# Expert layer: the routing weights' product with the second bias as one stacked f16 product of 98 rows in place of a fp32 product

### What is the reference?

```python
weights, indices = _gate(xf, gw, gb)
cw = jnp.zeros((T, E), xf.dtype).at[jnp.arange(T)[:, None], indices].add(weights)

def body(y, p):
    w1e, b1e, w3e, b3e, w2e, b2e, we = p
    h = jax.nn.silu(xf @ w1e + b1e) * (xf @ w3e + b3e)
    return (y + we[:, None] * (h @ w2e + b2e), None)
y0 = jnp.zeros_like(xf)
y, _ = jax.lax.scan(body, y0, (w1, b1, w3, b3, w2, b2, cw.T))
z = jax.nn.silu(xf @ sw1 + sb1) * (xf @ sw3 + sb3) @ sw2 + sb2
return (y + z).reshape(shape)
```

### What does the change do?

The bias and the weights are split into f16 parts that lie under one another in the 128 rows of the array: rows 0 to 31 are high weights with high bias, 32 to 63 high weights with low bias, 64 to 95 low weights with high bias, and rows 96 and 97 are ones with the high and the low part of the shared bias. For this the bias is loaded three times, GpSimd writes the routing weights in three copies, and they are transposed in 96 columns in place of 32. ScalarE copies the transposed weights twice (fp32 for the store, f16 for the product), and VectorE subtracts to get the low rows. The bias is split once, at step (0, 2) of the attention: one copy on ScalarE, six operations on GpSimd. The first batch's transposes go to bank 7 in place of bank 5, and TensorE's waits around them change with it. The high and low hidden tiles share memory with two attention tiles.

```diff
+CW_COPIES = 3
+B2_LOADS = CW_COPIES + 1
+CW_W = CW_COPIES * EXPERTS
+B2_ROWS = CW_W + 2
...
-        h_hi, h_lo = sb("h_hi", [P, HBUFS, SEQ], F16), sb("h_lo", [P, HBUFS, SEQ], F16)
+        h_hi = side_hi[:, :].rearrange("p (u t) -> p u t", u=HBUFS)
+        h_lo = side_lo[:, :].rearrange("p (u t) -> p u t", u=HBUFS)
...
+        CW_NORM = BATCHES + 1
+        B2_AT = 0, 2
+        CW_LOW_AT_FIRST, CW_LOW_AT = (11, 15), (10, 14)
...
-            return bank[5] if b == 0 else bank[4]
+            return bank[7] if b == 0 else bank[4]
...
-            sp.dma_start(b2[:, :], b2_d).then_inc(b2_loaded, 16)
+            for copy in range(CW_COPIES):
+                sp.dma_start(b2[copy * EXPERTS:(copy + 1) * EXPERTS, :], b2_d[0:EXPERTS, :]).then_inc(b2_loaded, 16)
+            sp.dma_start(b2[CW_W:B2_ROWS, :], b2_d[EXPERTS:EXPERTS + 1, :].partition_broadcast(B2_ROWS - CW_W))\
+                .then_inc(b2_loaded, 16)
...
-                    pe.wait_ge(cwt_ready, b * PAIRS_B + pair)
+                    pe.wait_ge(cw_split_ready, b * PAIRS_B + pair)
...
-                    tr = nc.tensor.transpose(cols(cw_bank(b)[0:EXPERTS, :], i), cols(cw, i, EXPERTS), ident)
+                    tr = nc.tensor.transpose(cols(cw_bank(b)[0:CW_W, :], i), cols(cw, i, CW_W), ident)
...
                 if (c, r) == CW_AT:
-                    pe.wait_ge(o_t_ready, Tile(c, r, -3).n + 1)
+                    pe.wait_ge(logit_step, (CW_NORM - BATCHES) * 2 + 1)
...
-                if (c, r) == CW_AT:
-                    pe.wait_ge(cwt_ready, PAIRS_B)
...
                 if isinstance(c, int) and c == LAST_C:
+                    pe.wait_ge(cw_split_ready, PAIRS_B)
                     norm_transpose(LAST_NORM - 1)
...
-                pe.wait_ge(cwt_ready, (b + 1) * PAIRS_B)
-                nc.tensor.matmul(bank[6 + b % 2][:, :], b2[:, :], cw_t[:, b % 2, :], start=True, stop=False)
+                pe.wait_ge(cw_split_ready, (b + 1) * PAIRS_B)
+                nc.tensor.matmul(bank[6 + b % 2][:, :], b2_split[:, :], cw_split[:, b % 2, :], start=True, stop=False)
...
+                nc.scalar.activation(cols(cw_split[0:CW_W, b % 2, :], pair, PAIR * P), cw_bank(b)[0:CW_W, 0:PAIR * P],
+                                     ACT.Copy).then_inc(cw_hi_ready, 1)
...
+                nc.scalar.activation(cw_split[0:CW_W, 0, :], cw_bank(0)[0:CW_W, :], ACT.Copy).then_inc(cw_hi_ready, PAIRS_B)
+
+            def b2_high():
+                act.wait_ge(b2_loaded, 16 * B2_LOADS)
+                nc.scalar.activation(b2_hi[:, :], b2[:, :], ACT.Copy).then_inc(b2_hi_ready, 1)
 
             def step(c, r):
+                if (c, r) == B2_AT:
+                    b2_high()
...
+            def cw_low(b, pair, pairs=1):
+
+                lo = CW_W - EXPERTS
+                out = cols(cw_split[lo:CW_W, b % 2, :], pair, PAIR * P * pairs)
+                dve.wait_ge(cw_hi_ready, b * PAIRS_B + pair + pairs)
+                nc.vector.tensor_tensor(out, cw_bank(b)[lo:CW_W, 0:PAIR * P * pairs], out, ALU.subtract)\
+                    .then_inc(cw_split_ready, pairs)
...
+                if (c, r) == (LOOP_END, 1):
+                    cw_low(0, 0, PAIRS_B)
...
                         routes(q, r)
+                        for pair in range(PAIRS_B):
+                            if b + 1 < BATCHES and q * CHUNK + r == (CW_LOW_AT_FIRST if b == 0 else CW_LOW_AT)[pair]:
+                                cw_low(b + 1, pair)
...
-                nc.gpsimd.tensor_tensor(expert(cw), expert(kept_p), expert(e_left), ALU.subtract).then_inc(cw_ready, 1)
+                copies = cw[:, 0:nt * CW_W].rearrange("p (t c e) -> p t c e", t=nt, c=CW_COPIES)
+                by_tile = lambda t: expert(t).rearrange("p (t e) -> p t e", t=nt).unsqueeze(2)\
+                    .to_broadcast([P, nt, CW_COPIES, EXPERTS])
+                nc.gpsimd.tensor_tensor(copies, by_tile(kept_p), by_tile(e_left), ALU.subtract).then_inc(cw_ready, 1)
...
+            def b2_parts():
+
+                pool.wait_ge(b2_presets, 3)
+                nc.gpsimd.tensor_tensor(b2_low[:, :], b2_block[:, :], ident[0:B2_ROWS, B2_ROWS - 1:B2_ROWS], ALU.add)                    .then_inc(b2_side, 1)
+                pool.wait_ge(b2_side, 1)
+                nc.gpsimd.tensor_tensor(b2_high[:, :], b2_one[:, :], b2_low[:, :], ALU.subtract).then_inc(b2_side, 1)
+                whole, other = b2_high[:, :], b2_low[:, :]
+                wide = lambda c: c.to_broadcast([B2_ROWS, DIM])
+                pool.wait_ge(b2_hi_ready, 1)
+                nc.gpsimd.tensor_tensor(b2_lo[:, :], b2[:, :], b2_hi[:, :], ALU.subtract).then_inc(b2_step, 1)
+                pool.wait_ge(b2_side, 2)
+                nc.gpsimd.tensor_tensor(b2_hi_part[:, :], b2_hi[:, :], wide(whole), ALU.mult).then_inc(b2_step, 1)
+                pool.wait_ge(b2_step, 2)
+                nc.gpsimd.tensor_tensor(b2_lo[:, :], b2_lo[:, :], wide(other), ALU.mult).then_inc(b2_step, 1)
+                pool.wait_ge(b2_step, 3)
+                nc.gpsimd.tensor_tensor(b2_split[:, :], b2_hi_part[:, :], b2_lo[:, :], ALU.add).then_inc(b2_ready, 1)
...
             def step(c, r):
                 bound_side(Tile(c, r, 2))
+                if (c, r) == B2_AT:
+                    b2_parts()
```

More of the change, by code:

```diff
@@ L82, in program @@
         fb = sb("fb", [P, FB_W], F32)
-        b2 = sb("b2", [EXPERTS + 1, DIM], F32)
+        b2 = sb("b2", [B2_ROWS, DIM], F32)
         def a(name):
@@ L146, in program @@
         e_left = sb("e_left", [P, TE], F32)
-        cw = sb("cw", [P, TE], F32)
-        cw_t = sb("cw_t", [EXPERTS + 1, 2, SEQ], F32)
+        cw = sb("cw", [P, TPB * CW_W], F32)
+        cw_t = sb("cw_t", [EXPERTS, 2, SEQ], F32)
+        cw_split = sb("cw_split", [B2_ROWS, 2, SEQ], F16)
+        b2_hi, b2_lo = sb("b2_hi", [B2_ROWS, DIM], F16), sb("b2_lo", [B2_ROWS, DIM], F16)
+        b2_hi_part, b2_split = sb("b2_hi_part", [B2_ROWS, DIM], F16), sb("b2_split", [B2_ROWS, DIM], F16)
+        b2_block, b2_one = sb("b2_block", [B2_ROWS, 1], F32), sb("b2_one", [B2_ROWS, 1], F32)
+        b2_low, b2_high = sb("b2_low", [B2_ROWS, 1], F32), sb("b2_high", [B2_ROWS, 1], F32)
         cw_all = sb("cw_all", [P, UNITS - 1, SEQ], F32)
@@ L205, in program @@
             sem("cwt_psum"), sem("cwt_ready"), sem("cw_stored"), sem("cw_spread"), sem("first_cw_spread"))
+        b2_presets, b2_side = sem("b2_presets"), sem("b2_side")
+        cw_hi_ready, cw_split_ready, b2_hi_ready, b2_step, b2_ready = (
+            sem("cw_hi_ready"), sem("cw_split_ready"), sem("b2_hi_ready"), sem("b2_step"), sem("b2_ready"))
         up_psum, gate_psum, silu_ready, u_ready, v_ready, h_hi_ready, h_lo_ready, h_used = (
@@ L702, in _ @@
                 up(0, j, j)
-            pe.wait_ge(b2_loaded, 16)
+            pe.wait_ge(b2_ready, 1)
             for b in range(BATCHES):
@@ L1005, in _ @@
             nc.vector.memset(g_score[:, :], -1.0).then_inc(presets, 1)
-            nc.vector.memset(cw_t[EXPERTS:EXPERTS + 1, :, :], 1.0).then_inc(presets, 1)
+            nc.vector.memset(cw_split[CW_W:B2_ROWS, :, :], 1.0).then_inc(presets, 1)
+            nc.vector.memset(b2_one[:, :], 1.0).then_inc(b2_presets, 1)
+            nc.vector.memset(b2_block[:, :], 0.0).then_inc(b2_presets, 1)
+            dve.wait_ge(b2_presets, 2)
+            nc.vector.memset(b2_block[EXPERTS:2 * EXPERTS, :], 1.0).then_inc(b2_presets, 1)
             nc.vector.memset(bo_pick[:, :], 0.0).then_inc(pick_cleared, 1)
```

### What does the profiler show before the change?

One profiled execution on the slowest core, in us unless ns is written; L12 is line 12 of the kernel. 1 busy time (PEld: TensorE's weight loads), 2 busy tenths in 40 slices (PEclk: granted clock), 3 DMA queues, 4 the chain that ended last, 5 costly groups with the idle time before them and its releaser, 6 DMA issues.

```text
span 233.4 us, 4136 instructions
## 1 busy us (share of the span) xinstructions
PE 211.5 (91%) x1123; PEld 110.5 (47%) x1123; DVE 182.5 (78%) x477; ACT 149.5 (64%) x275; POOL 152.8 (65%) x205
## 2 busy tenths in 40 slices
PE   6559489999888899999999999999999999999983
PEld 1323356677566654445443454443454444444431
DVE  4869868999999948899974989776789876568771
ACT  3384568776475577677678666665566766666661
POOL 1749998995765409988653876655676655555561
PEclk9997999999999999999999999999999999999999
DMA  5994000000000358654055586265584365575301
GB/s 177 327 425 197 1 4 1 0 3 0 0 4 0 74 120 180 150 122 92 0 134 122 118 180 142 43 147 105 120 180 145 81 139 122 112 180 157 113 1 46
DMA packets 12160, 24.89 MB, mean 107 GB/s; under 512 B 1099, under 2 KB 2028, under 8 KB 12140
## 3 DMA queue, kind: packets, MB, share of 16 engines
q1 hardware_dynamic: 12140, 24.66, 42.0%
HBM read 23.34 MB, written 1.31 MB: 106 GB/s over the span
## 4 chain that ended last, share of the span: by engine, by line
PE 53%; POOL 4%; DVE 4%; ACT 4%; issue 3%; POOLq 0%; DVEq 0%; ACTq 0%
PE bank L463 17%; PE bank L464 16%; PE bank L465 16%; POOL h_lo L1534 2%; PE bank L712 1%; PE bank L572 1%; POOL w_lo L1450 1%; DVE bank L1294 1%; DVE prob_t L1303 1%; PE bank L698 1%; ACT L913 1%; ACT h_hi L932 1%; ACT prob_t L834 1%; DVE smax L1163 0%; PE bank L600 0%
## 5 line engine op out<-in xcount | busy, mean ns | idle before, releaser
L1534 POOL TENSOR_TENSOR h_lo<-prob_t,h_hi 128x512 f16<-128x512 f32 x67 | 77.6, 1159 | 45.1 <-ACT h_hi L932 43.4
L1294 DVE SCALAR_TENSOR_TENSOR bank<-bank,fb,score 128x512 f32<-128x512 f32 x63 | 47.6, 755 | 20.6 <-PE bank L465 13.6
L924 ACT ACTIVATE score<-bank,fb 128x512 f32<-128x512 f32 x68 | 46.5, 684 | 19.0 <-PE bank L465 17.0
L932 ACT ACTIVATE h_hi<-prob_t 128x512 f16<-128x512 f32 x67 | 42.2, 629 | 22.0 <-DVE prob_t L1303 21.5
L463 PE MATMUL bank<-xt_hi,w_hi 128*128 128x512 f16 x136 | 51.6, 379 | 0.3 <-ACT score L924 0.3
L464 PE MATMUL bank<-xt_lo,w_hi 128*128 128x512 f16 x136 | 51.5, 379 | 0.0
L465 PE MATMUL bank<-xt_hi,w_lo 128*128 128x512 f16 x136 | 51.5, 379 | 0.0
L1303 DVE TENSOR_TENSOR prob_t<-bank,cw_all 128x512 f32<-128x512 f32 x63 | 43.6, 692 | 6.5
L463 PE MATMUL bank<-h_hi,w_hi 128*128 128x512 f16 (+1 forms) x69 | 26.0, 377 | 1.7 <-POOL h_lo L1534 1.4
L465 PE MATMUL bank<-h_hi,w_lo 128*128 128x512 f16 (+1 forms) x69 | 25.9, 376 | 0.0
L464 PE MATMUL bank<-h_lo,w_hi 128*128 128x512 f16 (+1 forms) x69 | 25.9, 376 | 0.0
(11 more groups left out here) (143 smaller groups left out, 337.8 us busy)
## 6 DMA issues: line engine op xcount, KB each, us to landing
cw_all<-cw_scratch SPq DMA_DIRECT2D x30, 512.0 KB, 6.5
w_raw<-w_in SPq DMA_DIRECT2D x3, 960.0 KB, 10.3
x<-x_in SPq DMA_DIRECT2D x4, 256.0 KB, 6.5
fside<-fside_in SPq DMA_DIRECT2D x1, 768.0 KB, 7.6
cw_all<-cw_scratch SPq DMA_DIRECT2D x2, 384.0 KB, 5.5
y_out<-x SPq DMA_DIRECT2D x3, 256.0 KB, 7.0
att<-att_in SPq DMA_DIRECT2D x1, 512.0 KB, 5.0
w_raw<-w_in SPq DMA_DIRECT2D x3, 128.0 KB, 6.9
```

The source lines that it names most:

```text
L924: nc.scalar.activation(silu[:, par, :], bank[2 * par][:, :], ACT.Silu, bias=cols(fb, FB_B1 + j, 1)).then_inc(silu_ready, 1)
L932: nc.scalar.activation(h_hi[:, (b + r) % HBUFS, :], h_v[:, (b + r) % 2, :], ACT.Copy).then_inc(h_hi_ready, 1)
L1294: nc.vector.scalar_tensor_tensor(h_u[:, :], h_u[:, :], cols(fb, FB_B3 + j, 1), silu[:, par, :], ALU.add, ALU.mult).then_inc(u_ready, 1)
L1534: nc.gpsimd.tensor_tensor(h_lo[:, at, :], h_v[:, (b + r) % 2, :], h_hi[:, at, :], ALU.subtract)\
```

### How fast was the old version?

| | |
|---|---|
| time, median of 3 runs | 237.89 us (235.88 to 240.01) |
| profiled execution | 235.27 us, span 233.4 us |
| PE busy | 211.5 us (91%) |
| DVE busy | 182.5 us (78%) |
| POOL busy | 152.8 us (65%) |
| ACT busy | 149.5 us (64%) |
| the 8 passes of the fp32 bias product (line 712) | 589 to 693 ns each as recorded |

### Did it help?

Run time went up by 2.2%.

The change made the kernel slower: 241.81 us (median of 4 runs, 240.62 to 242.04) against 236.88 us (4 runs, 234.86 to 240.01), a ratio of 1.0217 with a 95% interval of 1.0157 to 1.0276. The profiled execution took 241.9 us, with a span of 240.1 us against 233.4. The medians are of all runs and the ratios, with their intervals, are estimated from the fast runs, so that they are not quotients of the medians.

A forecast was written before the change was run, and what follows sets the result against it. TensorE was taken to bound the expert stage, VectorE to be the attention's busy engine. Terms of -2.5, +0.3 and +1.5 us gave -0.7, or 237.2 us from 237.89; set slightly lower at 236.9 us, range 234.0 to 239.3.

The forecast's parts named there:

- The collision: Attention stage: the bias split on GpSimd, put ahead of a norm's statistics, takes 2.4 us; perhaps 1.5 us stay.
- reading of ScalarE: Attention stage: ScalarE began to normalise as soon as the statistics were done, at 49.86 us, ahead of the next tile's exponentials.
- the sum: Whole kernel: -2.5 + 0.3 + 1.5 = -0.7 us, or 237.2 us from 237.89.
- The gain: Expert stage: one f16 pass of 0.22 us for 1.05 us removes 0.83 us in three batches, 2.5 us.
- The first batch's product: Expert stage: this product is not on the chain of waits and should give nothing.
- the added copies: Expert stage: copies on GpSimd and ScalarE mostly fit in idle time; 0.3 us allowed for all batches, VectorE's subtraction included.

### Why was the prediction wrong?

It forecast 236.9 us, a little faster, within 234.0 to 239.3; the change took 241.81 us against 236.88.

**The main cause of the loss is the split of the bias into f16 parts on GpSimd in the middle of the attention.** Put there alone, with its loads and the shared memory, in a kernel that kept its fp32 product, it cost 2.7 us (239.78 against 237.11 us, both with more warm-up products on TensorE ahead of its long wait near 25 us). With only its six GpSimd operations moved to a place where GpSimd is idle, the changed kernel got back 3.0 us (235.49 against 238.49 us, again with more warm-up). Without each kernel's longest runs the two differences are 3.2 and 3.1 us. With the split moved and more warm-up the changed kernel stood at 0.9906 of the kernel before, and the kernel before with the same warm-up at 0.992: with both edits nothing of the loss is left. With the split moved and no more warm-up it took 239.24 us against 237.84, in four runs too unsteady for a ratio.

**The collision was foreseen, its price was not.** The prediction saw that the split makes a norm's statistics late, that ScalarE normalises ahead of the exponentials, and that VectorE waits for what follows; it estimated 2.4 us on GpSimd (measured: 2.6) and took 1.5 us of it as lasting. That is the term that was mis-sized: the runs show 2.7 to 3.2. (Its reading of ScalarE was off by little: before the change ScalarE was busy with other work when the statistics came, and began 0.28 us behind the last of them.) In two traces in which the clock held, the stretch of one score tile behind the split grew by 1.6 us, close to the estimate; both were the quickest runs of their kernels. The rest is what the sum had no term for, TensorE's clock. In the profile of the changed kernel TensorE stood still for 1.62 us, its granted clock fell from 2.4 to 1.2 GHz, and the stretch grew by 3.09 us instead; VectorE, the busy engine of that stage, then waited 0.75 us for TensorE. All runs of these kernels agree: the median of their mean granted clocks was 0.976 of full speed with the early split and 0.984 without it in the kernel before, and 0.9805 and 0.985 in the changed kernel, all with more warm-up. Where in those runs it fell is not on record.

**The gain was half of what the sum took.** The f16 product took 0.22 us in place of 1.05, as forecast. But 0.83 us in three batches was read from the chain of the kernel before. The third and fourth batches became 0.8 and 0.9 us shorter. The second gained nothing, as TensorE now waited 0.72 us behind the shorter product for the hidden tile. That tile was late before the change too: VectorE had idled 3.11 us ahead of it in both kernels, and the tile was done only 0.1 us before the long product let TensorE go on. So a place on the chain had been read as a gain without asking what would end next. The first batch's product gave nothing, as forecast, and that batch grew by 0.5 us; among its new waits is one of 0.33 us for the routing weights in three copies, which GpSimd wrote in 0.59 us in place of 0.32. So the expert stage as a whole gave 1.1 us, the added copies included, where 2.5 less 0.3 were forecast. With the measured terms, 2.7 to 3.2 and -1.1, the sum is 1.6 to 2.1 us to the slow side; the measured difference was 4.9.

**The range was too narrow for the kernel before itself.** Of 19 later runs the quickest took 234.94 us and the slowest 243.68, and 17 on another chip had a median of 239.67 us, above the range. Its trace already had one fall of the clock, at 18 us. The changed kernel's trace had its first at 25 us, for 10 us, which cost 2.95 us by the sixth of the attention's 16 score tiles; the clock of the kernel before with more warm-up also fell at 27 us. So a fall there does not need the change. More warm-up took 2.6 us off the kernel before (239.67 to 237.11 us), and 3.3 us off the changed kernel with the split in its early place (241.81 to 238.49, not measured side by side). The Trainium skill, page "TensorE: Matmul & The Clock Gate", section "What's actually happening", says that the number of slow products at a kernel's start differs from run to run, with the phase of the monitor that sets the clock. No run here shows slow products at the start counted over several runs of one kernel; what the runs show is like it, over the whole span: the mean granted clock of the 19 runs of the kernel before lay between 0.939 and 0.992. And in the traces, each of another kernel, the first fall lay at 17 to 18 us, at 25 to 27 us, or far behind, at 63 us.

**What stays open.** Four runs of the change lay within 1.4 us of each other, all at the slow end, though the split explains only some 3 of their 5 us and the expert stage gained 1.1. The falls of the clock from 25 to 35 and from 87 to 90 us in its profile cover the remainder (2.95 and 1.6 us), and the mean granted clock of all four runs was 0.957 to 0.964, so that none of them was spared. The kernel before with more warm-up had a like fall at 82 us, which cost 1.7 us. But whether these four runs met the falls by chance or the change makes them likelier was not tried by more runs of it.

### What carries over to other kernels?

One-time preparation is not free because it is small: place it by what its engine does next and who waits for that, and look for a stretch where the engine idles, as GpSimd did for 3.5 us just before the expert stage. When a wait reaches TensorE, count the time at half clock that may follow, not the wait alone. And when a product on the chain gets shorter, ask in each place what TensorE will wait for next; in one of three batches nearly all of this gain turned into such a wait.

### What was not expected of the hardware?

TensorE's clock fell at the end of an idle time of 1.62 us, at 55.9 us, in the changed kernel, and held after 1.65 us in the kernel before with the split alone; the kernel before idled 3.29 us ahead of 26.45 us and kept its clock. In the slow stretches a product of 512 columns started every 0.43 us (57.24, 57.67, 58.09 us) in place of 0.22. The first operation of the split on GpSimd, an addition of 98x1, took 0.65 us at its first place, more than a subtraction of 98x128 (0.43 us); at the later place, just before the expert stage, it took 0.20 us. No run shows why.
